# A latent-attention and mixture kernel on one core: order and placement of the prologue's loads, small products and weight scales

## The diff under test

The loads of the two index rows move ahead of W_uq; the rotary tables and the segments move ahead of W_o. VectorE counts the indices before the first layernorm, each by one instruction with a running sum in place of a comparison and a reduction. All gathers start behind the swap of W_qr on GpSimd. The counts' products come before absT. absT, U and G are written so that products of neighbouring instructions lie in different halves of the array's rows and columns, four of them for G. `rotate(0)` goes ahead of all weight scales; those of w_down, and GpSimd's multiplication ahead of them, go behind attention's first batch and GpSimd's first grid; VectorE's loop over batches is written out.

```diff
--- before.py
+++ after.py
@@ -197,7 +197,7 @@
         wukv = take(H * HD)
         wuqT = take(H * QC).rearrange("p (h c) -> p h c", h=H)
         wukvT = take(H * 2 * KVC).rearrange("p (h c) -> p h c", h=H)
-        absT = take(H * QC, KVC).rearrange("p (h c) -> p h c", h=H)
+        absT = take(H * QC)[:, 0:H // 2 * QC].rearrange("p (r c) -> p r c", r=H // 2)
 
         G = arena[:, g_at:g_at + B * 8 * D].rearrange("p (b r n) -> p b r n", b=B, r=8)
 
@@ -327,8 +327,9 @@
         block = ctx.enter_context(nc.Block())
 
 
-        USED_JOB = 3 + 3 * (H // 4) + H // 2 + 3
-        M_JOB = USED_JOB + 4
+        USED_JOB = 3 + 2 * (H // 4) + 3
+        U_JOB = USED_JOB + 2 + H // 2
+        M_JOB = U_JOB + 4
         LAST_JOB = M_JOB + 4 * B
         FFN_EV = 2 * KD + J1
 
@@ -341,18 +342,18 @@
             for a in range(2):
                 sp.dma_start(wkvc[:, :, a, :], wkvc_d.rearrange("(k p) c -> p k c", p=P)).then_inc(on("wkvc_in"), 16)
             sp.dma_start(wkr, wkr_d).then_inc(on("wkr_in"), 16)
+            sp.dma_start(upi[:, :], upi_d.partition_broadcast(P)).then_inc(on("idx_in"), 16)
+            sp.dma_start(dni[:, :], dni_d.partition_broadcast(P)).then_inc(on("idx_in"), 16)
             sp.dma_start(wuq, wuq_d).then_inc(on("wuq_in"), 16)
             sp.dma_start(wukv[0:KVC, :], wuk_d).then_inc(on("wukv_in"), 16)
             sp.dma_start(wukv[KVC:2 * KVC, :], wuv_d).then_inc(on("wukv_in"), 16)
             xv = x_d.rearrange("(n p) d -> p n d", p=P)
             sp.dma_start(x[:, 0:TB, :], xv[:, 0:TB, :]).then_inc(on("x_in"), 16)
-            sp.dma_start(upi[:, :], upi_d.partition_broadcast(P)).then_inc(on("idx_in"), 16)
-            sp.dma_start(dni[:, :], dni_d.partition_broadcast(P)).then_inc(on("idx_in"), 16)
+            sp.dma_start(cst[:, first:mid], const_d[:, first:mid]).then_inc(on("tables_in"), 16)
+            sp.dma_start(seg, seg_d.rearrange("(n p) -> p n", p=P), allow_slow_non_contiguous=True).then_inc(on("seg_in"), 16)
             sp.dma_start(wo, wo_d.rearrange("(h p) n -> p h n", p=P)).then_inc(on("wo_in"), 16)
             sp.dma_start(wdq, wdq_d.rearrange("(k p) c -> p k c", p=P)).then_inc(on("wq_in"), 16)
             sp.dma_start(wqr[:, :, 0, :], wqr_d.rearrange("c (r n) -> c r n", r=H // 2)).then_inc(on("wq_in"), 16)
-            sp.dma_start(cst[:, first:mid], const_d[:, first:mid]).then_inc(on("tables_in"), 16)
-            sp.dma_start(seg, seg_d.rearrange("(n p) -> p n", p=P), allow_slow_non_contiguous=True).then_inc(on("seg_in"), 16)
             sp.dma_start(x[:, TB:NT, :], xv[:, TB:NT, :]).then_inc(on("xs_rest"), 16)
             sp.dma_start(raw_dn[:, :].rearrange("p (k i) -> p k i", k=KD), fd_d.rearrange("(k p) i -> p k i", p=P)).then_inc(on("fd_in"), 16)
             sp.dma_start(ctx64[:, :, :], ctx_d.rearrange("(b s) d -> s b d", b=B)).then_inc(on("late_in"), 16)
@@ -438,9 +439,6 @@
 
             po.wait_ge(on("cst_in"), 16)
             po.wait_ge(on("p_set"), 4)
-            po.wait_ge(on("wukv_in"), 32)
-            gather_rows(0, fg_d, 0, 5)
-
             po.wait_ge(on("ve0"), 1)
             po.tensor_tensor(rstd[:, 0:TB], ve[:, 0:TB], c("mhalf"), ALU.pow).then_inc(on("rstd0"), 1)
 
@@ -449,7 +447,7 @@
                 po.tensor_copy(wqr[:, :, 1, :].rearrange("p r (i h n) -> p r i h n", i=2, h=2)[:, :, i],
                                wqr[:, :, 0, :].rearrange("p r (h i n) -> p r h i n", i=2, h=2)[:, :, :, i]).then_inc(on("wqr2"), 1)
 
-            gather_rows(0, fg_d, 5, J1)
+            gather_rows(0, fg_d, 0, J1)
             gather_rows(1, fu_d, 0, J1)
             po.wait_ge(on("ve0"), 2)
             for b in range(1, B + 1):
@@ -459,11 +457,6 @@
             link = ch.link
             po.wait_ge(on("w_ev"), USED_JOB)
             po.wait_ge(on("fd_in"), 16)
-            for k in range(KD):
-                half = raw_dn[:, k * I1:(k + 1) * I1]
-                ins = po.tensor_tensor(half, half, dn_used[:, :], ALU.mult)
-            ins.then_inc(on("grid_w"), 1)
-
             for m, (parts, rows, width, w2, q) in enumerate(mats):
 
                 po.wait_ge(on("grid_a"), m + 1)
@@ -480,6 +473,11 @@
                 for c_ in pieces:
                     ins = po.tensor_tensor(q[0:parts, c_], w2[0:parts, c_], mag[0:parts, c_], ALU.subtract)
                 ins.then_inc(on("grid_q"), 1)
+                if m == 0:
+                    for k in range(KD):
+                        half = raw_dn[:, k * I1:(k + 1) * I1]
+                        ins = po.tensor_tensor(half, half, dn_used[:, :], ALU.mult)
+                    ins.then_inc(on("grid_w"), 1)
 
             def inverse_root(b, s):
                 po.wait_ge(on(f"ve{s}"), b + 1)
@@ -558,31 +556,18 @@
                          kvc[0:KVC, :], start=True, stop=True)
             close_bank(ins)
 
-            pe.wait_ge(on("wuq_in"), 16)
-            pe.wait_ge(on("wukv_in"), 32)
             uq_at, ukv_at, ab_at, m_at = [], [], [], []
             for w, done, n, parts in ((wuq, uq_at, QC, QC), (wukv, ukv_at, P, P)):
+                if w is wuq:
+                    pe.wait_ge(on("wuq_in"), 16)
+                else:
+                    pe.wait_ge(on("wukv_in"), 32)
                 for h4 in range(H // 4):
                     o = open_bank()
                     for i in range(4):
                         h = 4 * h4 + i
                         ins = pe.transpose(o[:, i * n:(i + 1) * n], w[:, h * HD:(h + 1) * HD], ident[0:parts, 0:parts])
                     done.append(close_bank(ins))
-
-            for h4 in range(H // 4):
-                pe.wait_ge(on("w_ev"), ukv_at[h4])
-                o = open_bank()
-                for i in range(4):
-                    h = 4 * h4 + i
-                    ins = mm(o[0:KVC, i * QC:(i + 1) * QC], wukvT[:, h, 0:KVC], wuqT[:, h, :], start=True, stop=True)
-                ab_at.append(close_bank(ins))
-
-            for h2 in range(H // 2):
-                pe.wait_ge(on("w_ev"), ab_at[h2 // 2])
-                o = open_bank()
-                for i in range(2):
-                    ins = mm(o[0:QC, i * 256:(i + 1) * 256], absT[:, 2 * h2 + i, :], kvc[0:KVC, :], start=True, stop=True)
-                close_bank(ins)
 
             pe.wait_ge(on("cnt"), 1)
             for f in range(2):
@@ -596,32 +581,54 @@
                 ins = mm(o[:, k * P:(k + 1) * P], cnt_1b[:, k:k + 1].broadcast_to([P, P]), identb[:, :], start=True, stop=True)
             assert close_bank(ins) == USED_JOB
 
+            for h8 in range(2):
+                pe.wait_ge(on("w_ev"), ukv_at[2 * h8 + 1])
+                o = open_bank()
+                for r in range(4):
+                    for a in range(2):
+                        h = 8 * h8 + 2 * r + a
+                        ins = mm(o[a * 64:(a + 1) * 64, r * QC:(r + 1) * QC], wukvT[:, h, 0:KVC], wuqT[:, h, :], start=True, stop=True)
+                ab_at.append(close_bank(ins))
+
+            for q in range(H // 4):
+                pe.wait_ge(on("w_ev"), ab_at[q // 2])
+                o = [open_bank()]
+                job[0] += 1
+                o.append(open_bank())
+                job[0] -= 1
+                for i in range(2):
+                    for a in range(2):
+                        half = slice(64 * a, 64 * a + 64)
+                        ins = mm(o[a][0:QC, i * 256:(i + 1) * 256], absT[half, 2 * q + i, :], kvc[half, :], start=True, stop=True)
+                        if i:
+                            close_bank(ins)
+            assert job[0] == U_JOB
+
             pe.wait_ge(on("wo_in"), 16)
             for r2 in range(4):
                 o = open_bank()
-                for i in range(2):
-                    for a in range(2):
+                for a in range(2):
+                    for i in range(2):
                         h = 4 * r2 + 2 * i + a
-                        ins = mm(o[a * 64:(a + 1) * 64, i * D:(i + 1) * D], wukvT[:, h, KVC:2 * KVC], wo[:, h, :],
+                        ins = mm(o[i * 64:(i + 1) * 64, a * D:(a + 1) * D], wukvT[:, h, KVC:2 * KVC], wo[:, h, :],
                                  start=True, stop=True)
-                m_at.append(close_bank(ins))
+                close_bank(ins)
             assert job[0] == M_JOB
             pe.wait_ge(on("w_ev"), M_JOB)
 
             def through(first, last):
 
-                for i in range(first, last):
-                    if i >= 4:
-                        pe.wait_ge(on("w_ev"), M_JOB + i - 3)
-                    o = bank(4 + i % 4)
-                    b, r2 = divmod(i, 4)
+                for j in range(first, last):
+                    b, q = divmod(j, 2)
+                    pe.wait_ge(on("w_ev"), M_JOB + max(0, 2 * j - 2))
                     for i2 in range(2):
-                        for a in range(2):
-                            h = slice(64 * a, 64 * a + 64)
-                            ins = mm(o[h, i2 * D:(i2 + 1) * D], kvc[h, b * SK:(b + 1) * SK], M[h, 2 * r2 + i2, :], start=True, stop=True)
```

(80 more changed lines are left out.)

## The computation

```python
def attention(q, kv, seg_id, W_kvc, W_dq, W_uq, W_qr, W_uk, W_kr, W_uv, W_o):    # 16 heads of 128, latent widths 64 and 96
    kv_c, q_c = kv @ W_kvc, q @ W_dq
    q_nope, q_rope = q_c @ W_uq, rope(q_c @ W_qr)        # by head
    k_nope, v = kv_c @ W_uk, kv_c @ W_uv
    k_rope = rope(kv_c @ W_kr)
    scores = (q_nope . k_nope + q_rope . k_rope) / sqrt(192)
    good = (k_ids <= seg_id) & (k_ids >= seg_id - 8)
    return (softmax(where(good, scores, NEG)) @ v) @ W_o

def ffn(x, w_gate, w_up, w_down, up_idx, down_idx):
    # qlinear: W[:, idx], scale of a row = max|.| / 448, rounded to fp8, product; t = silu(g) * u
    ...

x = x + attention(layernorm(x), ctx, ...)
x = x + ffn(layernorm(x), ...)
x = x + cross_attention(layernorm(x), ctx, mask)
x = x + mixture(layernorm(x), ...)
```

## The kernel as it stood

| what | value |
|---|---|
| median of 3 runs | 418.26 us (417.02 to 418.43) |
| profiled execution, time | 423.21 us |
| profiled execution, span | 421.3 us |
| PE (TensorE matmul) busy | 341.0 us, 81% |
| DVE (VectorE) busy | 283.6 us, 67% |
| ACT (ScalarE) busy | 194.0 us, 46% |
| POOL (GpSimd) busy | 108.4 us, 26% |
| mean granted TensorE clock, 1 is full | 0.883 |
| granted clock from 160 us to the end, PE busy there | 0.84, 208.62 us |
| gather of w_up, median from issue to landing | 3.1 us |

### Its profile

One profiled execution on the slowest core, in us unless ns is written; L12 is line 12 of the kernel. 1 busy time (PEld: TensorE's weight loads), 2 busy tenths in 40 slices (PEclk: granted clock), 3 DMA queues, 4 the chain that ended last, 5 costly groups with the idle time before them and its releaser, 6 DMA issues. The chain is left out here.

```text
span 421.3 us, 6816 instructions
## 1 busy us (share of the span) xinstructions
PE 341.0 (81%) x2408; PEld 236.8 (56%) x2411; DVE 283.6 (67%) x651; ACT 194.0 (46%) x450; POOL 108.4 (26%) x159
## 2 busy tenths in 40 slices
PE   4698978997989957554546786799989999999796
PEld 2564545875758746232324674487756555666364
DVE  1499996978988573899999976467663434444333
ACT  2474488769667196263643631234412232233220
POOL 2357706959380000000000101222234111110000
PEclk9998999899998999955665565879999999999999
DMA  7997001200000000599991052700004999999933
GB/s 185 303 272 162 19 1 3 81 0 0 1 0 0 2 0 0 141 264 242 230 233 33 2 182 62 218 2 26 25 21 148 302 270 264 256 252 252 242 69 101
DMA packets 43426, 51.21 MB, mean 122 GB/s; under 512 B 6278, under 2 KB 40998, under 8 KB 43174
## 3 DMA queue, kind: packets, MB, share of 16 engines
q1 hardware_dynamic: 41782, 47.17, 45.2%
q0 software_dynamic: 1616, 3.68, 3.6%
HBM read 48.73 MB, written 2.10 MB: 121 GB/s over the span
## 5 line engine op out<-in xcount | busy, mean ns | idle before, releaser
L925 PE MATMUL PS<-arena 128*128 128x256 bf16 x432 | 52.6, 273 | 0.0
L925 PEld LDWEIGHTS PS<-arena 128*128 128x128 bf16 x432 | 42.3, 98 | 5.0 <-issue 0.4
L486 POOL TENSOR_TENSOR rstd<-ve,cst 128x2 f32 x12 | 8.7, 733 | 132.5 <-DVE ve L1263 132.5
L1045 ACT ACTIVATE arena<-PS,arena 128x64 f32<-128x64 f32 x128 | 27.4, 370 | 20.8 <-DVE arena L1391 20.8
L1658 DVE TENSOR_SCALAR arena<-PS,wslot 128x256 f32<-128x256 f32 x16 | 7.7, 484 | 38.8 <-PE PS L969 38.8
L515 POOL DMA_INDIRECT arena<-xn_scratch,toki x17 | 16.5, 972 | 59.1 <-PE PS L935 51.7
L660 PE MATMUL PS<-arena 128*128 (+1 forms) x128 | 29.6, 389 | 0.7 <-ACT arena L1052 0.7
L660 PEld LDWEIGHTS PS<-arena 128*128 128x128 f32 x128 | 24.6, 196 | 4.4 <-issue 1.1
L1235 ACT CAST arena<-arena 128x256 bf16<-128x256 f32 x16 | 6.5, 405 | 42.0 <-DVE arena L1658 42.0
L987 ACT COPY arena<-PS 128x512 f32<-128x512 f32 (+3 forms) x33 | 17.5, 556 | 13.5 <-PE PS L569 5.5
L852 PE MATMUL PS<-arena,xT 128*128 128x352 f32 x64 | 21.1, 482 | 0.9 <-issue 0.9
(11 more groups left out here) (275 smaller groups left out, 813.5 us busy)
## 6 DMA issues: line engine op xcount, KB each, us to landing
arena<-in_L_ffn_w_gate SPq DMA_DIRECT2D x12, 704.0 KB, 11.0
arena<-in_L_ffn_w_up SPq DMA_DIRECT2D x12, 704.0 KB, 12.7
arena<-in_L_ffn_w_down SPq DMA_DIRECT2D x10, 448.0 KB, 12.0
slot<-in_L_ffn_w_gate SPq DMA_DIRECT2D x4, 704.0 KB, 11.1
slot<-in_L_ffn_w_up SPq DMA_DIRECT2D x4, 704.0 KB, 12.4
arena<-in_L_ffn_w_down SPq DMA_DIRECT2D x20, 128.0 KB, 10.7
arena<-in_L_xattn_W_o SPq DMA_DIRECT2D x1, 2048.0 KB, 17.1
slot<-in_L_ffn_w_down SPq DMA_DIRECT2D x4, 448.0 KB, 11.6
```

The source lines that it names most:

```text
L925: ins = mm(PS[:, n * D:(n + 1) * D], DT[:, u, n * P:(n + 1) * P], ysp[:, u, q, :], start=False, stop=False, skip_group_check=True)
L1045: ins = fn(sc[:, t, h, :], s[:, h, :], ACT.Exp, bias=nmax[:, t, h:h + 1])
```

## Timing with the edit

The edit saved 1.1% of the run time.

The changed kernel took 415.07 us in the median of 20 runs, the kernel before 419.24 us in 20 runs beside them. The ratio is 0.989 with a 95% interval of 0.9865 to 0.9915. Of 419.24 us that is 4.6 us less, with 3.6 to 5.7 us as the interval.

What follows compares the result with a forecast made beforehand. It took TensorE and ScalarE's copies to bound the prologue's end, with VectorE limiting the gain: 9 us earlier first maximum, less 2 and 1, plus 0.5, is 6.5 us off 418.3 us, giving 411.8 us, range 406.5 to 416.5 us.

Steps and rivals of the forecast that it cites:

- What bounds the prologue: End of the prologue: bound by TensorE and ScalarE's copies, with scores at 62.27 us released by the last copy of G.
- Start of attention: End of the prologue: first transpose at about 33 us, stretch behind it 17 us instead of 23, scores near 50 us.
- VectorE can't follow: Before attention: last gather issued near 49 us, landing 3 us later; w_up scales take 5 us; first maximum near 57.5 us.
- The mis-sized term: VectorE's first maximum in attention: claimed to come near 57.5 us, 9 us earlier than before.
- What batch 0 gives back: Batch 0: GpSimd's product stalling VectorE costs about 2 us, w_down scales about 1 us; ready scores return some 0.5 us.
- The return: Attention's batch 0: scores that are ready for both token tiles win back some 0.5 us.
- strongest way to a slower kernel: Attention: denser prologue brings TensorE's reduced clock earlier, losing some 9 us, giving 421 us; slower by over 0.5% 0.05.
- The rest shifted as it is: Program after batch 0: moves earlier unchanged, so the 6.5 us gain is kept to the end.

## Afterwards

### Why the prediction was right, and which term was off

The prediction said 411.8 us from a base of 418.3 us, 6.5 us less; measured were 415.07 us beside 419.24 us, 4.6 us less by the ratio 0.989.

**The main cause.** The kernel is faster because the prologue's products that use half of TensorE's array (absT, U) or a quarter of it (G) now run side by side. Attention therefore begins earlier: the first maximum comes 7.8 us earlier, and 2.6 us of that are given back in batch 0, the time from VectorE's first maximum to its first one of batch 1. With these products alone put back in their old form the kernel took 0.9981 of the time before, where the changed kernel took 0.989, so they are worth 3.8 of the 4.6 us (the interval of that run, 0.9947 to 1.0014, leaves room for 2.4 to 5.2 us). In that run U took 7.14 us, and in the changed kernel 3.70 us. absT took 1.54 us in the changed kernel, 2.85 us in the kernel before and 3.59 us in that run. The Trainium skill's page "TensorE: Matmul & The Clock Gate", section "Part 3: Packing small matmuls — row/col tiling", says that small products at different positions in the array run concurrently; these numbers agree.

**What the rest of the change is worth.** With the products in their old form and all else changed, the first maximum came at 63.35 us, 3.2 us earlier than in the kernel before, and batch 1's at 94.80 us, 2.1 us later: moved into batch 0, GpSimd's product of w_down and the scales of w_down took back more than was won.

**What bounds the prologue.** The prediction named TensorE and ScalarE's copies. That was half of it. VectorE worked 38.5 of the 40 us from 20 to 60 us in the kernel before, and its first maximum waited only 1.85 us for scores. Moving the rotation ahead of the scales in the kernel before, and nothing else, made the scores 0.8 us earlier and the first maximum 2.5 us later, and the time stayed (1.0009, interval 0.9958 to 1.006). The new form of the products in the kernel before, with nothing else changed, was not run. From the 1.5 us of those 40 that VectorE did not work and the wait of 1.85 us, an estimate is that it could have brought the first maximum at most some 3.4 us earlier, so that both bounds had to move; the change also counts indices in 9.1 us, by 19.3 us, where it took 15 us until 32.5 us, and defers the scales of w_down.

**Start of attention.** Predicted were 33 us for the first transpose and 50 us for the first scores, 17 us apart; it was 31.10 us and 48.59 us, 17.5 us apart. That VectorE can't follow, because all gathers now stand behind the swap of W_qr, was right: the last gather was forecast for 49 us and issued at 50.72 us, VectorE waited 3.72 us for the rows, and the first maximum came at 58.74 us in place of the forecast 57.5 us. With five of the gathers put back early it came at 55.75 us. Whether the kernel as a whole gains by that is less clear: 0.9812 of the time before by the four shortest of ten executions, while the other six took 417.76 to 421.15 us.

**The mis-sized term.** The forecast took 9 us for how much earlier the first maximum comes; it measured 7.76 us (66.50 less 58.74). One gather took 2.61 us in place of 0.98 us and the series began 0.4 us later than assumed. That is 1.2 us of the 1.9 us by which the sum was too large; the other 0.7 us lies within the interval of the measured gain (3.6 to 5.7 us).

**What batch 0 gives back.** Predicted were 2 us for GpSimd's product of w_down, 1 us for the scales of w_down and 0.5 us of return, 2.5 us in all. From the first maximum to that of batch 1 it is 28.78 us in place of 26.20 us, 2.6 us. The sum was right, but by luck, as the parts were not. The product held two VectorE instructions for 3.1 us (3.87 and 1.57 us in place of 1.65 and 0.68 us), yet with the product left out batch 0 is only 1.4 us shorter. The scales of w_down take 2.4 us (85.13 to 87.52 us), where VectorE had 1.67 us of idle time before. The return, from scores that are ready for both token tiles, is 1.2 us: the second maximum follows the first by 2.78 us in place of 3.94 us. And what the forecast left out: VectorE waited 0.66 and 1.99 us for ScalarE in batch 0, where it had waited 0.56 us.

**The clock.** The prediction's strongest way to a slower kernel was a denser prologue that brings the lower clock. The clock did fall, to 1.2 GHz from about 62 to 72 us, but not behind dense work: TensorE had stood idle for 4.93 us. With 12 unread products in that gap it stayed at full. The Trainium skill's page "TensorE: Matmul & The Clock Gate", section "What's actually happening", has it that the throttled state is the default and activity releases it, and the two runs agree. No price of the lower clock shows here: with the gap filled, batch 0 took 29.64 us in place of 28.78 us, as VectorE's stall at GpSimd's product was then longer (4.87 us for the instruction that otherwise took 3.87 us).

**The rest shifted as it is.** Roughly. The lead was 5.2 us at batch 1's maximum and 7.35 us at the last attention add; in between, the profiled execution of the kernel before met low-clock stretches (rotary products of batch 3 in 5.41 us, where the changed kernel took 3.72 us). The times show 4.6 us, with 5.7 us as the upper end of the interval. So 7.35 us is the lead of two single executions, and how much of a lead of 5 to 7 us is lost behind attention stays open.

### What to carry to other kernels

When two engines each fill a stage, a gain on one is worth only what the other's queue lets through: add up the second engine's work, and what it waits for, before pricing the first. Work that is deferred out of a full stage keeps its price where it lands; a long two-input GpSimd operation is best put where VectorE has no two-input operation on the critical path. Faster products that then wait leave TensorE idle, so look at the granted clock behind each new gap, and at whether anything was waiting for TensorE at all.

### What the runs showed of the hardware

- At two GpSimd operations with two inputs of 128x704 each, one behind the other (3.3 to 4.3 us together), one VectorE operation with two inputs in SBUF took 3.87 to 4.87 us in place of 1.6 us or 0.69 us, in all six kernels that had them, in batch 0 or in the first rotation; in the two without them none did. In all six the VectorE operation began first by the profile, 0.1 to 2.5 us ahead, and in three of them it should have been over by then, so which GpSimd instruction holds it is open: GpSimd's spans are rough. Where it met only GpSimd's shorter operations (88x256, about 0.8 us each) the rotation's instructions took 0.67 to 1.04 us. The Trainium skill's page "SBUF — State Buffer", section "Who interferes with whom", says that a VectorE instruction with two SBUF inputs contends with a GpSimd instruction that reads SBUF; the runs with and without the product agree.
- A comparison with a running sum over 88x704 took 0.94 us and 0.08 us for the read of the sum, where comparison and reduction took about 0.58 and 0.88 us.
- absT's 16 products took 1.54 us when neighbours wrote different halves of the columns, and 2.85 us (kernel before) or 3.59 us (products put back) when they did not. U's 16, in different halves of the rows, took 3.70 us in place of 7.14 us. M's products, which alternated between column halves before as after, took 3.67 us in either order.
- After 4.93 us without work the granted clock was 0.50 to 0.52 from 62 to 72 us, with TensorE at work again; in the run with the gap filled it was 1.00 throughout 60 to 70 us. A shorter gap was followed by it too: with GpSimd's product left out, TensorE waited 2.29 and 1.70 us and the clock was 0.66 in the mean of 60 to 70 us.
